# ScalarE takes every bias of the last FFN, VectorE and GpSimd the products with the leaves; the first attention's third subtraction moves up; other early dummy matmuls

## The chip, the cores and the metric

One Trainium2 chip, all eight cores. Each core takes one batch entry (a 128x128 tile of x and a context of 120 rows) and no core sends anything to another. The time is the device time of the slowest core in microseconds (us), and the median of the runs is what counts.

## The reference, cut to what matters

Four residual stages follow each other on x (8 x 128 tokens x 128):

```python
x = x + xattn0(ctx, ctx, layernorm(x))        # 16 heads of 8, 120 keys
x = x + moe0(layernorm(x))                    # 2 shared, 16 routed experts, top 4, gelu
x = x + xattn1(layernorm(x), ctx, mask)       # one head of 128
x = x + ffn1(layernorm(x))                    # below
```

The last one holds three "fast feedforward" nets (q, k, v) of 16 leaves each, 64 hidden units to a leaf, and an attention over their outputs:

```python
leaf = walk of a tree of depth 4 by sign(x @ node_w + node_b)
hidden = relu(x @ w1 + b1) * one_hot(leaf)
out = hidden @ w2 + one_hot(leaf) @ b2
```

and then softmax(q k^T / sqrt(128)) v.

## The kernel before, in words

Every engine has its own program, written out by hand, and semaphores tie them together; an engine runs its list in order. The instruction order in each block is therefore the schedule.

**The start.** TensorE begins with dummy matmuls on a zero tile (`warm`, L534 to L539): five of 512 columns and one of 256, until the load of x has landed and ScalarE has tiled the query weights. Then it folds the query and key weights (L546), transposes the centred x (L551), spreads the layer norm's factor (`RB0`, L554) and makes the queries (`QT0_P`, L557), with dummies of 128, 256 and 384 columns in between. VectorE multiplies the queries by the factor (`qT0`, L408).

**The first attention.** `scores(p)` (L563) gives the scores of four tiles of heads, from which VectorE takes each row's negated maximum (`negmax`, L388); `scoresT_of` (L568) gives the transposed scores, and `less_max(p)` (L575) adds the negated maximum to them in PSUM. ScalarE takes the exponent (`probT`, L313), and `denominators(p)` and `values(p)` (both through `attend`, L582) sum it. The order of these calls is written out: less_max(0), the centred output weights (L619), less_max(1), denominators(0), less_max(2), denominators(1), less_max(3), values(0), values(1), denominators(2), denominators(3), values(2), values(3). VectorE then takes the reciprocal of the denominators (L417) and makes `onT` (L420), which the output product waits for (L639).

**The last FFN.** Its hidden layer has 24 chunks of 128 rows, in six groups of four; groups 0 and 1 are net q, 2 and 3 net k, 4 and 5 net v. Groups 0 and 1 are computed from x ahead of its norm (L710) and VectorE scales them into SBUF (`scaled`, L496); the other four come scaled from TensorE (`ffn_up`, L735) and are read from PSUM. `BY_ACT = (2, 1, 4)`: for these ScalarE adds the bias and takes the relu, one chunk per instruction (`bias_relu`, L355), and GpSimd multiplies by `taken`, the one-hot leaves (L296). `BY_DVE = (0, 3, 5)`: for these VectorE does it all in two instructions of 512 columns, an addition (L507) and a maximum with a product (L511). `taken` is ready after L501. `ffn_down` (L750) multiplies the groups by the second weights in the order 0, 1, 2, 3 and half of 4; then TensorE waits for `qT` (ScalarE, L363) and `kT` (VectorE, L520) and makes the self scores (L776), the rest of 4 and half of 5, the transposition of the probabilities (L780), the rest of 5, and the last product (L784). VectorE's list has `kT` behind its last group.

Of the kernel before, what the change touches and what calls it, by code (L numbers as in the profile page):

```python
# [16 lines left out]
ALU = mybir.AluOpType  # L17
# [4 lines left out]
B, T, D = 8, 128, 128  # L22
# [8 lines left out]
GATE_AT = 2  # L31
NETS, LEAVES, NODES, DEPTH = 3, 16, 15, 4
CH = 8
BY_DVE = (0, 3, 5)
BY_ACT = (2, 1, 4)
RAW = 2
PARTS = 3
EPS = 1e-5
# [18 lines left out]
def build(nc: bass.Bass, x, ctxT, packv, packc, tree, up0, down0, w1, w2, leafb, out):  # L57
    stack = ExitStack()
    with stack:
# [3 lines left out]
        def sem(name):  # L63
            return stack.enter_context(nc.semaphore(name))
# [110 lines left out]
        s_leaf, s_nd, s_right, s_cnt, s_taken = (  # L175
            sem("leaf_step"), sem("node_scores"), sem("node_right"), sem("leaf_counts"), sem("leaves_taken"))
        s_rb3, s_raw, s_scaled = sem("rstd3_taken"), sem("raw_up"), sem("raw_scaled")
        s_fup, s_ba, s_bv, s_hp, s_hv, s_net, s_q, s_k, s_v = (
            sem("ffn_up"), sem("biased_act"), sem("biased_dve"), sem("hidden_pool"), sem("hidden_dve"), sem("net_out"), sem("q_taken"), sem("k_taken"), sem("v_taken"))
        s_ss, s_sm, s_se, s_sr, s_spT, s_sT2, s_so, s_x3f, s_out = (  # L180
            sem("self_scores"), sem("self_max"), sem("self_exp"), sem("self_reciprocal"), sem("self_pT_psum"), sem("self_pT"),
            sem("self_out"), sem("x3_full"), sem("out_ready"))
# [35 lines left out]
        def _(pool):  # L218
# [72 lines left out]
            pool.tensor_scalar(x3full[:, :], xc[3][:, 0:D], xc[3][:, D:DM], p1rec[:, :], ALU.add, ALU.mult).then_inc(s_x3f, 1)  # L291

            pool.wait_ge(s_taken, 1)
            for i, g in enumerate(BY_ACT):
                pool.wait_ge(s_ba, i + 1)
                pool.tensor_tensor(hid[:, 4 * g:4 * g + 4, :], biased[:, 4 * g:4 * g + 4, :], taken_of(g), ALU.mult).then_inc(s_hp, 1)  # L296

        @block.scalar
        def _(act):
            act.dma_start(xw[:, :], x).then_inc(s_x, 16)  # L300
            act.wait_ge(s_x, 16)
            act.activation(wqt[:, :, :], xw[:, None, X_WQ:X_WQ + HD].broadcast_to([128, HEADS, HD]), ACT.Copy).then_inc(s_wqt, 1)
            act.wait_ge(s_ct, 16)
            for j in range(GROUPS):
                act.activation(keys_by[:, j, :], ctxT_sb[:, 0:S2], ACT.Copy, scale=xw[:, X_KQ + j:X_KQ + j + 1]).then_inc(s_keys, 1)
            act.wait_ge(s_x0Tp, 1)
            act.activation(x0T[:, :], X0T_P[:, 0:T], ACT.Copy).then_inc(s_x0T, 1)
            act.wait_ge(s_rb0p, 1)
            act.activation(rb0[:, :], RB0[:, 0:T], ACT.Copy).then_inc(s_rb0, 1)

            for p in range(PER):
                act.wait_ge(s_sT, p + 1)
                act.activation(probT[:, p, :], SCT[p][0:S2, :], ACT.Exp, scale=SCALE).then_inc(s_p, 1)  # L313

            act.wait_ge(s_cvop, 1)
            act.activation(cvoc[:, :], CVO_P[:, :], ACT.Copy).then_inc(s_cvoc, 1)
            for i, dst, kw in ((0, kT1, {"bias": pc[:, C_BK:C_BK + 1]}), (1, vT1, {"bias": pc[:, C_BV:C_BV + 1]})):
                act.wait_ge(s_cp, 2)
                act.activation(dst[:, :], CTXW[:, i * 128:i * 128 + S2], ACT.Identity, **kw).then_inc(s_cpr, 1)
            act.wait_ge(s_xcTp, 1)  # L320
            act.activation(xcT[1][:, :], XT1[:, 0:T], ACT.Copy).then_inc(s_xcT, 1)
            act.wait_ge(s_cp, 4)
            act.activation(aK[:, :], CTXP[:, 0:S2], ACT.Copy).then_inc(s_cpr, 1)
            act.activation(cB[:, :], CTXP[:, 128:128 + S2], ACT.Copy).then_inc(s_cpr, 1)
            act.wait_ge(s_lsh, 1)
            act.activation(lexp[:, :], lshift[:, :], ACT.Exp).then_inc(s_lexp, 1)

            act.wait_ge(s_const, 2)
            act.activation(tiny[:, 1:2], tiny[:, 0:1], ACT.Gelu)
            for i, (c0, c1) in enumerate(GELUS):  # L330
                act.wait_ge(s_up, i + 1)
                act.activation(gelu[:, c0:c1, :].rearrange("p c t -> p (c t)"), UP[i][:, 0:(c1 - c0) * T], ACT.Gelu).then_inc(s_ge, 1)

            act.wait_ge(s_cp, 5)
            act.activation(vo[:, :], CTXP[0:S2, 256:256 + D], ACT.Copy, accum_out=vosum[:, :]).then_inc(s_cpr, 1)
            act.activation(tiny[:, 2:3], tiny[:, 0:1], ACT.Exp)
            act.wait_ge(s_xcTp, 2)
            act.activation(xcT[2][:, :], XT2[:, 0:T], ACT.Copy).then_inc(s_xcT, 1)
            act.wait_ge(s_leaf, 2)
            act.activation(lpart[1][:, :, :], lres[:, :, :], ACT.Copy).then_inc(s_leaf, 1)  # L340
            act.wait_ge(s_ax, 1)
            act.activation(p1[:, :], s1[:, :], ACT.Exp, bias=s1max[:, :]).then_inc(s_ae, 1)
            act.wait_ge(s_apT, 1)
            act.activation(p1T[:, :], P1T_P[0:S2, 0:T], ACT.Copy).then_inc(s_aT, 1)
            act.wait_ge(s_xcTp, 3)
            act.activation(xcT[3][:, :], ZT[:, 0:T], ACT.Copy).then_inc(s_xcT, 1)

            def bias_relu(g):

                if g < RAW:  # L350
                    act.wait_ge(s_scaled, g + 1)
                else:
                    act.wait_ge(s_fup, g - RAW + 1)
                for k in range(4 * g, 4 * g + 4):
                    last = act.activation(biased[:, k, :], scaled[:, k, :] if g < RAW else FUP[g % 4][:, k % 4 * T:(k % 4 + 1) * T], ACT.Relu,  # L355
                                          bias=pc[:, C_B1 + k:C_B1 + k + 1])
                last.then_inc(s_ba, 1)

            for g in BY_ACT:
                bias_relu(g)  # L360

            act.wait_ge(s_net, 1)
            act.activation(qT[:, :], FACC[0][:, 0:T], ACT.Copy, scale=SCALE).then_inc(s_q, 1)  # L363
            act.wait_ge(s_sm, 1)
            act.activation(p2[:, :], SS[:, 0:T], ACT.Exp, bias=smax[:, :], accum_out=p2sum[:, :]).then_inc(s_se, 1)
            act.wait_ge(s_spT, 1)
            act.activation(p2T[:, :], P2T_P[:, 0:T], ACT.Copy).then_inc(s_sT2, 1)

        @block.vector
        def _(dve):  # L370
# [131 lines left out]
                              ALU.is_ge).then_inc(s_taken, 1)  # L502
            scale_raw(1)

            def hidden(g, src):

                dve.tensor_tensor(biased[:, 4 * g:4 * g + 4, :], src, pc[:, C_B1 + 4 * g:C_B1 + 4 * g + 4, None].broadcast_to([128, 4, T]),  # L507
                                  ALU.add).then_inc(s_bv, 1)
                dve.wait_ge(s_bv, BY_DVE.index(g) + 1)
                dve.wait_ge(s_taken, 1)  # L510
                dve.scalar_tensor_tensor(hid[:, 4 * g:4 * g + 4, :], biased[:, 4 * g:4 * g + 4, :], 0.0, taken_of(g), ALU.max, ALU.mult  # L511
                                         ).then_inc(s_hv, 1)

            dve.wait_ge(s_scaled, 1)
            hidden(0, scaled[:, 0:4, :])
            for g in BY_DVE[1:]:
                dve.wait_ge(s_fup, g - RAW + 1)
                hidden(g, FUP[g % 4][:, :].rearrange("p (c t) -> p c t", t=T))
            dve.wait_ge(s_net, 2)
            dve.tensor_copy(kT[:, :], FACC[1][:, 0:T]).then_inc(s_k, 1)  # L520
            dve.wait_ge(s_ss, 1)
# [11 lines left out]
        def _(pe):  # L533
            def warm(count, where=bank[7], width=512):  # L534

                for _ in range(count):
# [1 line left out]
                              stop=True)  # L538

            pe.wait_ge(s_zero, 1)  # L540
            warm(5)
            warm(1, width=256)

            pe.wait_ge(s_x, 16)
            pe.wait_ge(s_wqt, 1)
            pe.matmul(FOLD[:, 0:D], wqt[:, :, :].rearrange("k h e -> k (h e)"),  # L546
                      xw[:, None, X_WK:X_WK + HD].broadcast_to([128, HEADS, HD]), start=True, stop=True).then_inc(s_fold, 1)
            warm(1, width=128)
            pe.wait_ge(s_id, 2)
            pe.wait_ge(s_x0c, 1)  # L550
            pe.transpose(X0T_P[:, 0:T], x0b[:, 0:D], ident[:, :]).then_inc(s_x0Tp, 1)  # L551
            warm(1, width=256)
            pe.wait_ge(s_r0, 1)
            pe.transpose(RB0[:, 0:T], rstd[:, 0:1].broadcast_to([T, 128]), ident[:, :]).then_inc(s_rb0p, 1)  # L554
            pe.wait_ge(s_wqk, 1)
            pe.wait_ge(s_x0T, 1)
            pe.matmul(QT0_P[:, 0:T], wqk[:, :], x0T[:, :], start=True, stop=True).then_inc(s_qp, 1)  # L557
# [60 lines left out]
            pe.wait_ge(s_center, 2)  # L618
            pe.matmul(WOC_P[:, :], pv[:, V_WO:V_WO + 128], center[:, :], start=True, stop=True).then_inc(s_wocp, 1)  # L619
            less_max(1)  # L620
            denominators(0)
            less_max(2)
            denominators(1)
            less_max(3)
            values(0)
            values(1)
            denominators(2)
            denominators(3)
            values(2)
            values(3)  # L630
# [89 lines left out]
            pe.wait_ge(s_xn, 2)  # L720
            pe.matmul(NODE[0:NETS * NODES, 0:T], pc[:, C_ND:C_ND + NETS * NODES], xnT[3][:, :], start=True, stop=True).then_inc(s_nd, 1)

            def read(g):

                if g < RAW:
                    pe.wait_ge(s_scaled, g + 1)
                else:
                    pe.wait_ge(*((s_ba, BY_ACT.index(g) + 1) if g in BY_ACT else (s_bv, BY_DVE.index(g) + 1)))

            def ffn_up(g):  # L730
                if g >= 4:
                    read(g - 4)
                for i in range(4):
                    c = 4 * g + i
                    last = pe.matmul(FUP[g % 4][:, i * T:(i + 1) * T], w1_sb[:, c * 128:(c + 1) * 128], xnT[3][:, :],  # L735
# [15 lines left out]

            def ffn_down(g, i0=0, i1=4):
                net = 4 * g // CH
                pe.wait_ge(*((s_hp, BY_ACT.index(g) + 1) if g in BY_ACT else (s_hv, BY_DVE.index(g) + 1)))
                pe.wait_ge(s_w2, 16)
                for k in range(4 * g + i0, 4 * g + i1):
                    last = net_add(net, w2_sb[:, k, :], hid[:, k, :], False, k % CH == CH - 1)
# [10 lines left out]
                net_add(net, ldown[:, net, :], taken[:, net, :], True, False)  # L768
            ffn_up(4)
            ffn_up(5)  # L770
            for g in range(4):
                ffn_down(g)
            ffn_down(4, 0, 2)
            pe.wait_ge(s_q, 1)
# [104 lines left out]
```

## Time and profile before

| | |
|---|---|
| median of 3 runs | 47.44 us (47.44 to 47.59) |
| the profiled execution | 47.43 us |
| its span, slowest core (3) | 45.4 us |
| spans of the eight cores | 43.0 to 45.4 us |
| busy in the span | TensorE 39.0 us (86%), VectorE 24.3, ScalarE 18.0, GpSimd 16.4 |
| DMA | 5.33 MB, all loads landed by half of the span |

The span runs from the first to the last instruction of a core; the profiled time is 2.0 us more, which lies around it. PE is TensorE, PEld its weight loads, DVE VectorE, ACT ScalarE, POOL GpSimd. A group's number of instructions stands behind an x; the time at the start of a timeline's row is counted from the span's start. Where a row says x4, its time reaches from the first start to the last end. A matmul in fp32 leaves two records.

### The profile page before, as it was taken

To read this page: it belongs to the slowest core of one execution; us is meant where nothing else is said; L and a number is where in the kernel's file an instruction comes from. 1 tells how busy PE (TensorE), PEld (TensorE's weight loads), DVE (VectorE), ACT (ScalarE), POOL (GpSimd) and SP (SyncE) were. 2 spreads that over 40 slices of the span, in tenths; PEclk is the share of its full clock that TensorE was granted. 3 is DMA by queue.
4 is the path that set the end of the run, shared out by engine and by line. 5 is a ranking of instruction groups with operands and counts; after the bars stand their busy time and mean duration, and the time that the engine had idled before them with its cause. 6 is when DMAs were issued, how large, how long until landed. Compare 5 with 4: busy or idle time off the path is not lost.

```text
span 45.4 us, 903 instructions; the slowest of 8 cores (43.0 to 45.4 us)
## 1 busy us (share of the span) xinstructions
PE 39.0 (86%) x327; PEld 29.3 (65%) x327; DVE 24.3 (54%) x65; ACT 18.0 (40%) x51; POOL 16.4 (36%) x44
## 2 busy tenths in 40 slices
PE   1999999997999988999999699999992699999400
PEld 1226642976678756999924199788990699987200
DVE  0025120799807346729755565376999998221320
ACT  0949400008560744999942520007696002015000
POOL 4995182000195039892531003500569920000000
PEclk9999999999999999999999999999999999999995
DMA  0222998799999998998300000000000000000001
GB/s 0 64 60 57 198 248 202 157 319 299 307 373 313 314 339 249 325 346 303 130 11 0 0 14 0 7 0 0 0 0 0 0 0 0 0 0 0 0 0 57
DMA packets 1503, 5.33 MB, mean 117 GB/s; under 512 B 175, under 2 KB 860, under 8 KB 1244
## 3 DMA queue, kind: packets, MB, share of 16 engines
q1 hardware_dynamic: 1356, 5.21, 38.6%
q10 hardware_dynamic: 144, 0.08, 0.6%
q8 instruction: 2, 0.03, 0.3%
q14 instruction: 1, 0.01, 0.1%
HBM read 5.22 MB, written 0.07 MB: 116 GB/s over the span
## 4 chain that ended last, share of the span: by engine, by line
PE 72%; DVE 13%; issue 5%; ACT 3%; DVEq 0%
PE bank L750 12%; PE bank L537 8%; PE bank L582 5%; PE bank L661 5%; PE bank L676 5%; PE bank L563 4%; PE bank L710 4%; PE bank L568 4%; DVE biased L507 4%; DVE hid L511 3%; PE bank L575 3%; PE bank L735 2%; PE bank L546 2%; PE bank L557 1%; ACT probT L313 1%
## 5 line engine op out<-in xcount | busy, mean ns | idle before, releaser
L537 PE MATMUL bank<-zero 128*128 128x512 f16 (+3 forms) x18 | 6.4, 458 | 1.0 <-DVE zero L392 1.0
L296 POOL TENSOR_TENSOR hid<-biased,taken 128x512 f32<-128x512 f32 x3 | 3.9, 1307 | 3.6 <-ACT biased L355 3.6
L750 PE MATMUL bank<-hid,w_sb 128*128 128x128 f32 x32 | 3.8, 278 | 1.3 <-DVE hid L511 1.3
L750 PEld LDWEIGHTS bank<-hid,w_sb 128*128 128x128 f32 x32 | 3.6, 192 | 1.5 <-DVE hid L511 1.5
L313 ACT ACTIVATE probT<-bank 120x512 f32<-120x512 f32 x4 | 2.3, 597 | 5.5 <-PE bank L575 5.4
L222 POOL TENSOR_TENSOR rstd<-ve,minushalf 128x1 f32<-128x1 f32 x3 | 1.7, 568 | 7.5 <-DVE ve L376 7.5
L735 PE MATMUL bank<-x3nT,w_sb 128*128 128x128 f32 x32 | 4.3, 283 | 0.0
L735 PEld LDWEIGHTS bank<-x3nT,w_sb 128*128 128x128 f32 x32 | 3.8, 191 | 0.3 <-issue 0.2
L355 ACT ACTIVATE biased<-bank,pc 128x128 f32<-128x128 f32 x8 | 2.3, 362 | 3.9 <-PE bank L735 3.9
L537 PEld LDWEIGHTS bank<-zero 128*128 128x128 f16 x18 | 2.2, 127 | 2.4 <-issue 1.1
L388 DVE TENSOR_REDUCE negmax<-bank 128x4 bf16<-128x480 f32 x4 | 2.4, 649 | 2.1 <-PE bank L563 2.1
L511 DVE SCALAR_TENSOR_TENSOR hid<-biased,taken 128x512 f32<-128x512 f32 x3 | 3.2, 1059 | 0.1
L661 PE MATMUL bank<-x1nT,up_sb 128*128 128x128 f32 x18 | 2.4, 279 | 0.2 <-DVE x1nT L384 0.2
L568 PEld LDWEIGHTS bank<-qT,keys_by 32*120 32x120 f32 x32 | 2.0, 319 | 0.9 <-issue 0.9
L661 PEld LDWEIGHTS bank<-x1nT,up_sb 128*128 128x128 f32 x18 | 2.2, 191 | 0.4 <-issue 0.4
L266 POOL TENSOR_TENSOR downc<-down_sb,downc 128x768 f32<-128x768 f32 (+1 forms) x2 | 2.3, 1158 | 0.1
L750 PE MATMUL bank<-w_sb,hid 128*128 128x128 f32 x16 | 2.3, 275 | 0.0
L710 PE MATMUL bank<-x3cT,w_sb 128*128 128x128 f32 x16 | 2.2, 281 | 0.0
L263 POOL TENSOR_SCALAR downc<-dsum 128x9 f32<-128x9 f32 x1 | 0.3, 279 | 5.2 <-DVE dsum L415 5.2
L710 PEld LDWEIGHTS bank<-x3cT,w_sb 128*128 128x128 f32 x16 | 2.0, 194 | 0.1
L676 PE MATMUL bank<-downc,gated 128*128 128x129 f32 x16 | 2.0, 280 | 0.0
L563 PE MATMUL bank<-keys_by,qT 32*128 32x480 f32 x8 | 2.0, 1083 | 0.1
(185 smaller groups left out, 80.1 us busy)
## 6 DMA issues: line engine op xcount, KB each, us to landing
w_sb<-in_w SPq DMA_DIRECT2D x2, 1536.0 KB, 14.6
down_sb<-in_down SPq DMA_DIRECT2D x1, 576.0 KB, 6.1
up_sb<-in_up SPq DMA_DIRECT2D x1, 576.0 KB, 9.5
pc<-in_packc SPq DMA_DIRECT2D x1, 318.0 KB, 7.1
pv<-in_packv SPq DMA_DIRECT2D x1, 192.0 KB, 2.7
leafb_sb<-in_leafb SPq DMA_DIRECT2D x1, 192.0 KB, 9.5
xw<-in_x ACTq DMA_DIRECT2D x1, 74.0 KB, 2.3
ctxT_sb<-in_ctxT SPq DMA_DIRECT2D x1, 64.0 KB, 2.1
```

The costliest lines, as they stand in the source:

```text
L296: pool.tensor_tensor(hid[:, 4 * g:4 * g + 4, :], biased[:, 4 * g:4 * g + 4, :], taken_of(g), ALU.mult).then_inc(s_hp, 1)
L313: act.activation(probT[:, p, :], SCT[p][0:S2, :], ACT.Exp, scale=SCALE).then_inc(s_p, 1)
L388: dve.tensor_reduce(negmax[:, p, :], SC[p][:, 0:GROUPS * S2].rearrange("t (j k) -> t j k", k=S2), AX.X, ALU.max, negate=True).then_inc(s_n ...
L511: dve.scalar_tensor_tensor(hid[:, 4 * g:4 * g + 4, :], biased[:, 4 * g:4 * g + 4, :], 0.0, taken_of(g), ALU.max, ALU.mult).then_inc(s_hv, 1)
L537: pe.matmul(where[:, 0:width], zero[:, :].broadcast_to([128, 128]), zero[:, :].broadcast_to([128, width]), start=True, stop=True)
L563: pe.matmul(SC[p][:, 0:GROUPS * S2], qT0[32 * p:32 * p + 32, :], keys_by[32 * p:32 * p + 32, :, :].rearrange("d j k -> d (j k)"), start=Tr ...
L568: pe.matmul(SCT[p][0:S2, j * T:(j + 1) * T], keys_by[32 * p:32 * p + 32, j, :], qT0[32 * p:32 * p + 32, :], start=(j == 0), stop=False, ti ...
L661: last = pe.matmul(UP[i][:, (c - c0) * T:(c - c0 + 1) * T], up0_sb[:, c * 128:(c + 1) * 128], src[:, :], start=True, stop=True)
L676: return pe.matmul(Y1[:, 0:DM], src[:, c, :], downc[:, c, :], start=first, stop=last)
L710: done = pe.matmul(FUP[c // 4][:, c % 4 * T:(c % 4 + 1) * T], w1_sb[:, c * 128:(c + 1) * 128], xcT[3][:, :], start=True, stop=True)
L735: last = pe.matmul(FUP[g % 4][:, i * T:(i + 1) * T], w1_sb[:, c * 128:(c + 1) * 128], xnT[3][:, :], start=True, stop=True)
L750: return pe.matmul(FACC[net][:, 0:128], *((w, act) if net < 2 else (act, w)), start=start, stop=stop)
```

## The change

ScalarE adds the bias and takes the relu for all six groups, in the order 2, 0, 1, 3, 4, 5. VectorE multiplies groups 0, 1, 4 and 5 by the leaves, in one plain product each, and GpSimd groups 2 and 3. TensorE's second product takes them in the order 2, 0, 1, 3, then half of 4. In the first attention less_max(2) stands ahead of denominators(0), less_max(3) ahead of denominators(1), and values(0) and denominators(2) change places with values(1) as the diff shows. The first dummies are six of 512 columns; the one of 128 behind the fold goes, the one of 256 becomes 384, and one of 512 is added ahead of the queries.

```diff
-BY_DVE = (0, 3, 5)
-BY_ACT = (2, 1, 4)
+BIASED = (2, 0, 1, 3, 4, 5)
+BY_POOL = (2, 3)
+BY_DVE = (0, 1, 4, 5)
@@ gpsimd
             pool.wait_ge(s_taken, 1)
-            for i, g in enumerate(BY_ACT):
-                pool.wait_ge(s_ba, i + 1)
+            for g in BY_POOL:
+                pool.wait_ge(s_ba, BIASED.index(g) + 1)
                 pool.tensor_tensor(hid[:, 4 * g:4 * g + 4, :], biased[:, 4 * g:4 * g + 4, :], taken_of(g), ALU.mult).then_inc(s_hp, 1)
@@ scalar
-            for g in BY_ACT:
+            for g in BIASED:
                 bias_relu(g)
@@ vector
-            def hidden(g, src):
-
-                dve.tensor_tensor(biased[:, 4 * g:4 * g + 4, :], src, pc[:, C_B1 + 4 * g:C_B1 + 4 * g + 4, None].broadcast_to([128, 4, T]),
-                                  ALU.add).then_inc(s_bv, 1)
-                dve.wait_ge(s_bv, BY_DVE.index(g) + 1)
-                dve.wait_ge(s_taken, 1)
-                dve.scalar_tensor_tensor(hid[:, 4 * g:4 * g + 4, :], biased[:, 4 * g:4 * g + 4, :], 0.0, taken_of(g), ALU.max, ALU.mult
-                                         ).then_inc(s_hv, 1)
-
-            dve.wait_ge(s_scaled, 1)
-            hidden(0, scaled[:, 0:4, :])
-            for g in BY_DVE[1:]:
-                dve.wait_ge(s_fup, g - RAW + 1)
-                hidden(g, FUP[g % 4][:, :].rearrange("p (c t) -> p c t", t=T))
+            dve.wait_ge(s_taken, 1)
+            for g in BY_DVE:
+                dve.wait_ge(s_ba, BIASED.index(g) + 1)
+                dve.tensor_tensor(hid[:, 4 * g:4 * g + 4, :], biased[:, 4 * g:4 * g + 4, :], taken_of(g), ALU.mult).then_inc(s_hv, 1)
             dve.wait_ge(s_net, 2)
             dve.tensor_copy(kT[:, :], FACC[1][:, 0:T]).then_inc(s_k, 1)
@@ tensor, the start
             pe.wait_ge(s_zero, 1)
-            warm(5)
-            warm(1, width=256)
+            warm(6)
...
-            warm(1, width=128)
             pe.wait_ge(s_id, 2)
             pe.wait_ge(s_x0c, 1)
             pe.transpose(X0T_P[:, 0:T], x0b[:, 0:D], ident[:, :]).then_inc(s_x0Tp, 1)
-            warm(1, width=256)
+            warm(1, width=384)
             pe.wait_ge(s_r0, 1)
             pe.transpose(RB0[:, 0:T], rstd[:, 0:1].broadcast_to([T, 128]), ident[:, :]).then_inc(s_rb0p, 1)
+            warm(1)
             pe.wait_ge(s_wqk, 1)
@@ tensor, the first attention
             less_max(1)
+            less_max(2)
             denominators(0)
-            less_max(2)
+            less_max(3)
             denominators(1)
-            less_max(3)
             values(0)
+            denominators(2)
             values(1)
-            denominators(2)
             denominators(3)
@@ tensor, the last FFN
             def ffn_up(g):
                 if g >= 4:
-                    read(g - 4)
+                    pe.wait_ge(s_scaled, g - 3)
...
             def ffn_down(g, i0=0, i1=4):
                 net = 4 * g // CH
-                pe.wait_ge(*((s_hp, BY_ACT.index(g) + 1) if g in BY_ACT else (s_hv, BY_DVE.index(g) + 1)))
+                pe.wait_ge(*((s_hp, BY_POOL.index(g) + 1) if g in BY_POOL else (s_hv, BY_DVE.index(g) + 1)))
...
-            for g in range(4):
+            for g in BIASED[0:4]:
                 ffn_down(g)
```

## Rows read from the trace of the kernel before

**Rows 1.** Span and granted clock of three of the eight cores.
```profile
core 0: 44.0 us, clock 1.000
...
core 3: 45.4 us, clock 0.987
...
core 6: 43.0 us, clock 0.984
```

**Rows 2.** Timeline of TensorE, the scores: core 3, then core 0 (start, length, both us).
```profile
6.24 1.98 PE L563 MATMUL bank<-keys_by,qT 32*128 32x480 f32 x8
8.01 1.93 PE L568 MATMUL bank<-qT,keys_by 32*120 32x128 f32 x32
...
6.26 1.52 PE L563 MATMUL bank<-keys_by,qT 32*128 32x480 f32 x8
7.62 1.04 PE L568 MATMUL bank<-qT,keys_by 32*120 32x128 f32 x32
```

**Rows 3.** Timeline of core 3, the start up to the queries.
```profile
2.24 0.15 PEld L537 LDWEIGHTS bank<-zero 128*128 128x128 f16 x1 [0.28 <-issue]
2.67 0.15 PEld L537 LDWEIGHTS bank<-zero 128*128 128x128 f16 x1 [0.28 <-issue]
3.55 0.77 PE L546 MATMUL bank<-xw,wqt 128*128 128x128 f32 x2
4.21 0.42 PE L551 MATMUL bank<-ident,x0b 128*128 128x128 f32 x1
4.43 0.42 PE L537 MATMUL bank<-zero 128*128 128x256 f16 x1
4.76 0.48 PE L554 MATMUL bank<-ident,rstd 128*128 128x128 f32 x1
5.09 0.77 PE L557 MATMUL bank<-x0T,wqk 128*128 128x128 f32 x2
```

**Rows 4.** Timeline of the first attention: four rows of core 3, the last of core 0.
```profile
10.43 1.10 ACT L313 ACTIVATE probT<-bank 120x512 f32<-120x512 f32 x2 [4.88 <-PE bank L575]
11.17 0.43 PE L582 MATMUL bank<-probT,ones 120*32 120x128 f32 x8 [0.28 <-ACT probT L313]
11.53 0.43 PE L575 MATMUL bank<-identh,negmax 128*120 128x128 f16 x4
12.00 1.32 ACT L313 ACTIVATE probT<-bank 120x512 f32<-120x512 f32 x2 [0.47 <-PE bank L575]
...
7.81 2.35 DVE L388 TENSOR_REDUCE negmax<-bank 128x4 bf16<-128x480 f32 x4 [1.60 <-PE bank L563]
```

**Rows 5.** Timeline of core 3, the last FFN from the end of its first product.
```profile
30.98 1.14 ACT L355 ACTIVATE biased<-bank,pc 128x128 f32<-128x128 f32 x4 [3.87 <-PE bank L735]
...
32.30 2.00 PE L735 MATMUL bank<-x3nT,w_sb 128*128 128x128 f32 x16
...
32.49 1.28 ACT L355 ACTIVATE biased<-scaled,pc 128x128 f32<-128x128 f32 x4 [0.38 <-DVE scaled L496]
33.68 1.11 ACT L355 ACTIVATE biased<-bank,pc 128x128 f32<-128x128 f32 x4
...
34.01 1.55 DVE L511 SCALAR_TENSOR_TENSOR hid<-biased,taken 128x512 f32<-128x512 f32 x1
...
39.49 0.29 DVE L520 COPY kT<-bank 128x128 f32<-128x128 f32 x1 [1.04 <-PE bank L750]
...
39.92 0.46 PE L776 MATMUL bank<-kT,qT 128*128 128x128 f32 x2
```

**Rows 6.** The chain that ended last, core 3 (start, length): the second product.
```profile
35.61 4.29 PE bank L750 x36
```

**Rows 7.** Single lines of the last FFN (ns: shortest, median, longest).
```profile
L355 ACT ACTIVATE biased<-bank,pc x8: 345/364/379, 31.0 to 34.4; 128x128 f32<-128x128 f32 x8
L355 ACT ACTIVATE biased<-scaled,pc x4: 386/386/402, 32.5 to 33.4; 128x128 f32<-128x128 f32 x4
...
L296 POOL TENSOR_TENSOR hid<-biased,taken x3: 1157/1158/1606, 32.3 to 35.0; 128x512 f32<-128x512 f32 x3
...
L511 DVE SCALAR_TENSOR_TENSOR hid<-biased,taken x3: 693/933/1550, 34.0 to 37.8; 128x512 f32<-128x512 f32 x3
```

More of the change, by code:

```diff
@@ L177, in build @@
         s_rb3, s_raw, s_scaled = sem("rstd3_taken"), sem("raw_up"), sem("raw_scaled")
-        s_fup, s_ba, s_bv, s_hp, s_hv, s_net, s_q, s_k, s_v = (
-            sem("ffn_up"), sem("biased_act"), sem("biased_dve"), sem("hidden_pool"), sem("hidden_dve"), sem("net_out"), sem("q_taken"), sem("k_taken"), sem("v_taken"))
+        s_fup, s_ba, s_hp, s_hv, s_net, s_q, s_k, s_v = (
+            sem("ffn_up"), sem("biased"), sem("hidden_pool"), sem("hidden_dve"), sem("net_out"), sem("q_taken"), sem("k_taken"), sem("v_taken"))
         s_ss, s_sm, s_se, s_sr, s_spT, s_sT2, s_so, s_x3f, s_out = (
@@ L721, in _ @@
             pe.matmul(NODE[0:NETS * NODES, 0:T], pc[:, C_ND:C_ND + NETS * NODES], xnT[3][:, :], start=True, stop=True).then_inc(s_nd, 1)
[L723 to L728, printed above, removed]
             def ffn_up(g):
                 if g >= 4:
-                    read(g - 4)
+                    pe.wait_ge(s_scaled, g - 3)
                 for i in range(4):
```

## The prediction

> **What bounds the kernel now.** I read the spans of the cores first, because the time is that of the slowest. They differ by more than this change could be expected to move: 45.4 us on core 3, 44.0 on core 0, 43.0 on core 6 [rows 1]. All cores run the same list, so I looked for the place where they part, in TensorE's timeline. The first scores start at 6.24 on core 3 and at 6.26 on core 0, but the eight records take 1.98 us and 1.52, and the 32 of the transposed scores 1.93 and 1.04 [rows 2]. So core 3 goes through the scores at half the pace and core 0 changes pace within the first of the two groups. The transposed scores start at 8.01 and 7.62 and end at 9.94 and 8.66: 1.28 apart, and with the subtraction behind them nearly the whole 1.4 between the spans. The dummies start 0.43 us apart [rows 3], which for 512 columns is 1.2 GHz. Core 0 is at 2.4 GHz from about 7.2, core 3 only from about 10. The column of the granted clock [rows 1] does not tell the cores apart here (1.000 and 0.987, core 6 at 0.984 is the quickest), so I go by the pace of equal work. **The slowest core is the one whose clock rose last.** What TensorE did before: gaps for the landing of x, for the centred x, for the factor and for the queries.
>
> Then I read the chain of waits of core 3 and the timelines of its two changed stages. In the first attention TensorE stands still for 0.28 us until the first exponent is there, and only later does ScalarE stand still for 0.47 until the third subtraction is done [rows 4]. In the last FFN TensorE has its first product out at 34.30 and starts the second at 35.61, because group 0 is first in its order and VectorE needs two instructions for it, the second of 1.55 us ending at 35.57 [rows 5]. From there it works without a gap for 4.29 us to the self scores [rows 6], so those 1.3 us are lost to the end.
>
> **The last FFN, worked out.** Four activations from PSUM take 1.11 to 1.14 us, one alone 0.36, so they follow each other at 0.25 to 0.26; four from SBUF take 1.28 with 0.39 for one, so 0.30 [rows 5, 7]. ScalarE starts group 2 at 30.98 as now, group 0 four steps later at 32.02 (its scaled tile is there at 30.8), group 1 at 33.21, group 3 at 34.40, group 4 at 35.40, group 5 at 36.40, ending at 37.51. The first products of groups 2 to 5 are out by 34.30, so nothing else holds ScalarE. GpSimd does group 2 from 32.27 to 33.43 as now, and group 3 from 35.6 to 36.8 at 1.16 (1.6 at worst) [rows 7]. VectorE's product of two SBUF tiles is not in the trace as a plain one; the nearest is L511, the same sizes and the same second operand, 0.69 without GpSimd beside it and 1.55 with it all the way [rows 7]. I take 0.69, since by the times above GpSimd is busy beside at most one of the four: group 0 is ready at 34.05, group 1 at 35.22, group 4 at 37.3 to 37.5, group 5 at 38.24. TensorE needs 4.29 / 36 x 8 = 0.95 us per group [rows 6]. It takes group 2 from 34.25, group 0 from 35.2, group 1 from 36.15, group 3 from 37.1, half of 4 from 38.05, and is through at 38.5. Every group is there before its turn, group 3 by 0.3 us. `kT` needs net k (38.1) and stands behind group 5 on VectorE (38.24), so it ends at 38.53; `qT` on ScalarE stands behind the last bias, 37.8, covered. The self scores started 0.14 after `kT` (39.49 + 0.29 to 39.92 [rows 5]), so 38.67 in place of 39.92: **1.25 us gained**. The bound from TensorE alone is 1.4. From below: if VectorE's last product costs 1.55, 0.86 of it goes, and 0.4 stays. The removed additions and the waits of VectorE are off the path; the simpler wait of ffn_up names the same semaphore and value, so it is worth nothing. Late next is ScalarE's chain of 24, then TensorE itself, and these are 0.2 apart. The tail behind the self scores waits on the same four steps as now and moves along.
>
> One page speaks against this part. The trace has four bias and relu activations in 1.11 to 1.28 us. The Trainium skill, "ScalarE: Activation LUTs", section "Rules for kernel authors", says to do relu and add on VectorE and to budget about 0.3 us for each ACTIVATE with a bias operand and about 0.83 ns per element. By that, an estimate from the page, 24 of 128 columns would be 9.7 us in place of the 6.5 of my sum, and the self scores would start about 3.2 us later than I have them.
>
> **The first attention.** less_max(2) moves into the idle 0.28 us. On core 3 it fits at once. On a core that has reached full pace the maxima are the limit: four in 2.35 from 7.81 [rows 4], so the third is there at 9.57 and the subtraction starts only some 0.15 us ahead of where denominators(0) started (core 3's gap again: the first exponent starts the same time after the first subtraction on each). It takes 0.36 (11.17 to 11.53 is one such block [rows 4]). So the work behind moves up by 0.15 at least and 0.36 at most, and ScalarE's later exponents come sooner than they are needed. The count of blocks stays. I take **0.2**. The other changes of order only follow the exponents; at nothing, since TensorE stays busy, and the bound if one has to wait for the third or fourth exponent is the gap of 0.28, which would give the 0.2 back. The projection behind needs `onT` and moves along.
>
> **The dummies.** Pace at 1.2 GHz: 0.43 for 512 columns. The sixth dummy grows from 256 to 512 columns and ends at about 3.53, where the fold starts at 3.55 anyway [rows 3]: nothing, 0.1 on a core where x lands early. The removed 128 and the grown 384 leave the factor's transposition at 4.76, since that waits for GpSimd. A transposition occupies 0.22 (4.21 to 4.43), so the new dummy of 512 runs from 4.97 to 5.40 and the queries, now at 5.09, start at 5.40: **0.31 us lost** at 1.2 GHz [rows 3]. In exchange about 0.4 us of TensorE's idle time ahead of the scores is filled with work. On core 0 the same kernel reached 2.4 GHz at 7.2, and this was with those gaps. I take it that with them filled no core stays at 1.2 GHz until 10, and that the slowest is then like core 0. That is worth 1.4 us. Of the 0.31, half is made good, since 0.31 us less of the scores is done at 1.2 GHz before the rise and is done afterwards in half the time: 0.15 against. **Net 1.26 us.** The bounds: 0.31 lost where the clock still rises at 10, 2.4 - 0.3 = 2.1 gained if every core came out like core 6.
>
> The trace shows the rise at different moments on cores with the same list. The Trainium skill, "TensorE: Matmul & The Clock Gate", section "What's actually happening", has it that the default is throttled, that activity releases the throttle, and that the moment differs from run to run; by that page the penalty of the start is under 1% of a typical kernel, which here would be under 0.45 us in place of the 1.4 between cores 3 and 0.
>
> **Sum.** 1.25 + 0.2 + 1.26 = 2.7 us off the profiled 47.43 (span 45.4 and 2.0 around it), that is **44.7 us**. The profiled run is 0.01 from the median of 47.44, so it needs no correction. The loads stay hidden: all landed by half of the span, and their users move up by 1.5 us at most before the second FFN.
>
> **Rivals.** *The clock still rises late on some core.* With eight cores one bad case is enough. For it: core 3 saw only a little less work than core 0 before 7 us and rose 3 us later, so the border is near and I cannot place it from one execution. Against: the filled gaps are larger than that difference. Time: 47.43 + 0.31 - 0.28 - 1.25 = 46.2. Chance 0.18.
>
> *VectorE and GpSimd hold each other up.* For it: VectorE's L511 takes 1.55 beside GpSimd, and GpSimd's own 1.6 [rows 7]. Against: after group 3 GpSimd has no work left, by about 36.8. Price: the last product at 1.55, tail gain 0.39. Time: 47.43 - 1.26 - 0.2 - 0.39 = 45.6. Chance 0.07.
>
> *ScalarE becomes the bound and the kernel slower.* Its 24 activations would not overlap but cost up to 0.402 each, the longest row [rows 7]: 30.98 + 9.65 = 40.63, then 0.04 + 0.69 + 0.29 + 0.14 to the self scores at 41.8, 1.87 later than now. 47.43 + 1.87 - 1.26 - 0.2 = 47.8. It decides from 0.39 us per activation on. Against: twelve of them ran in 3.8 us in this trace, with a wait of 0.38 in it. Chance 0.03. The budget for an ACTIVATE in the Trainium skill ("ScalarE: Activation LUTs", "Rules for kernel authors"), an estimate of 0.41 us each from its figures, would be enough for it.
>
> *The change doesn't do what it says:* the order of waits leaves the hole of 1.3 us (group 3 late on GpSimd instead of group 0), and only front gains remain, 46.0. Chance 0.04.
>
> **Numbers.** The forecast has 0.68 (its own range 44.2 to 45.2, by the clock rising some tenths sooner or later and the bounds of the attention), the rivals 0.18, 0.07, 0.04 and 0.03. The range has to reach to 46.2 to leave out no more than 2 in 10: 44.2 to 46.2. A measurement of this kernel can tell about 0.3% (0.15 us) from no change. All cases but the ScalarE one are beyond that on the quick side: faster 0.95, same 0.02, slower 0.03.
>
> **What would show it.** In the new profile: no core with 1.9 us for the 32 transposed scores, spans of the cores within about 1.2 us; queries at 5.4 on a core at 1.2 GHz; the first denominators right behind the third subtraction; six groups of biases in 6.5 us; TensorE's wait ahead of the second product under 0.1 us and none over 0.3 until the self scores. The forecast is wrong if a core still shows both score groups at half pace, or if activations come more than 0.3 us apart, or if `kT` waits for a product longer than 1 us.

## The result, and the profile after

The changed kernel takes **44.09 us** (median of 4 runs, 43.88 to 44.27) against 47.44 for the kernel before beside it (47.39 to 47.59): a ratio of 0.9295, 95% interval 0.9245 to 0.9346. That is 3.35 us less. The forecast was 2.7 us less, 44.7 us, with a range from 44.2: the direction and the three places of the gain were right, the size was not, and the measured time lies 0.11 us below the range. The profiled execution took 44.09 us, with a span of 42.1 us on its slowest core. Some executions below are over 1.5% above the fastest of their kernel; the ratios leave them out, and where a median contains them they are named beside it.

Spans of the quickest and of the slowest core:

```profile
core 0: 41.4 us, clock 0.998
...
core 3: 42.1 us, clock 0.985
```

All eight lie within 0.7 us of each other, against 2.4 us before [rows 1]. Timeline of TensorE, the scores on core 3, the slowest, and on core 0:

```profile
5.38 0.64 PE L547 MATMUL bank<-x0T,wqk 128*128 128x128 f32 x2
6.40 1.20 PE L553 MATMUL bank<-keys_by,qT 32*128 32x480 f32 x8
7.43 1.04 PE L558 MATMUL bank<-qT,keys_by 32*120 32x128 f32 x32
...
5.83 1.09 PE L553 MATMUL bank<-keys_by,qT 32*128 32x480 f32 x8 [0.22 <-DVE qT L409]
6.74 1.05 PE L558 MATMUL bank<-qT,keys_by 32*120 32x128 f32 x32
```

The queries start at 5.38 on core 3 in place of 5.09 [rows 3], which is the price of the new dummy. But no core needs 1.9 us for the transposed scores any more [rows 2]: core 3 changes pace early in the first group of scores, core 0 ahead of it.

The chain that ended last on core 3 (start, length), its pieces in the last FFN:

```profile
29.02 6.55 ACT biased L356 x24
...
35.60 0.69 DVE hid L509
36.29 0.21 DVE kT L511
...
36.64 0.46 PE bank L759 x2
```

In the last FFN the chain now runs through ScalarE's 24 activations. The timeline of core 3 there:

```profile
30.04 2.45 ACT L356 ACTIVATE biased<-scaled,pc 128x128 f32<-128x128 f32 x8
...
30.35 2.00 PE L718 MATMUL bank<-x3nT,w_sb 128*128 128x128 f32 x16
31.42 0.69 DVE L509 TENSOR_TENSOR hid<-biased,taken 128x512 f32<-128x512 f32 x1 [0.91 <-ACT biased L356]
...
32.19 3.76 PE L733 MATMUL bank<-hid,w_sb 128*128 128x128 f32 x32
32.37 3.19 ACT L356 ACTIVATE biased<-bank,pc 128x128 f32<-128x128 f32 x12
...
33.58 1.16 POOL L297 TENSOR_TENSOR hid<-biased,taken 128x512 f32<-128x512 f32 x1 [2.11 <-ACT biased L356]
34.57 0.72 DVE L509 TENSOR_TENSOR hid<-biased,taken 128x512 f32<-128x512 f32 x1 [1.36 <-ACT biased L356]
```

TensorE goes from its first product to its second without a wait, where it had stood for 1.3 us; and 12 activations from PSUM in 3.19 us are 0.26 to 0.27 each, though a single record lasts 0.36 to 0.45: they overlap.

Where the 3.3 us of span came from, core 3 against core 3. In the kernel before, the first less_max and the output product of core 3, then the first less_max of core 0:

```profile
9.87 0.53 PE L575 MATMUL bank<-identh,negmax 128*120 128x128 f16 x4
...
15.34 0.46 PE L639 MATMUL bank<-cvoc,onT 128*128 128x129 f32 x2
...
8.62 0.40 PE L575 MATMUL bank<-identh,negmax 128*120 128x128 f16 x4
```

In the changed kernel the first less_max of core 3 starts at 8.43 (below) against 9.87, 1.44 earlier; from there to the output product (13.39) 4.96 us against 5.47, 0.51 less; from the start of the last eight chunks of the first product (L718 at 30.35, L735 at 32.30 before [rows 5]) to the self scores 6.29 against 7.62, 1.33 less. The stretch in between is equal (16.96 us both times).

### The profile page after: what moved, and what is told of

The parts are those of the page before. It is cut to its first block, busy times and chain, and to the rows that moved or that the text cites. A ratio compares the mean times of both kernels' runs of the same rounds, so it can differ in the third digit from the quotient of the medians.

```text
span 42.0 us, 910 instructions; the slowest of 8 cores (41.4 to 42.1 us)
## 1 busy us (share of the span) xinstructions
PE 36.9 (88%) x327; PEld 28.3 (67%) x327; DVE 21.0 (50%) x63; ACT 20.9 (50%) x63; POOL 14.8 (35%) x43
## 2 busy tenths in 40 slices
DMA packets 1504, 5.34 MB, mean 127 GB/s; under 512 B 175, under 2 KB 860, under 8 KB 1244
## 4 chain that ended last, share of the span: by engine, by line
PE 60%; ACT 17%; DVE 13%; issue 3%; DVEq 0%
ACT biased L356 16%; PE bank L528 10%; PE bank L651 5%; PE bank L666 5%; PE bank L572 5%; PE bank L700 5%; DVE negmax L389 4%; PE bank L733 3%; PE bank L553 3%; PE bank L718 3%; PE bank L565 2%; DVE hid L509 2%; PE bank L536 1%; PE bank L690 1%; PE bank L767 1%
## 5 line engine op out<-in xcount | busy, mean ns | idle before, releaser
L528 PE MATMUL bank<-zero 128*128 128x512 f16 (+1 forms) x18 | 7.0, 492 | 1.0 <-DVE zero L393 1.0
L356 ACT ACTIVATE biased<-bank,pc 128x128 f32<-128x128 f32 x16 | 4.3, 391 | 3.9 <-PE bank L718 3.9
L718 PE MATMUL bank<-x3nT,w_sb 128*128 128x128 f32 x32 | 4.3, 283 | 0.0
L509 DVE TENSOR_TENSOR hid<-biased,taken 128x512 f32<-128x512 f32 x4 | 2.8, 699 | 3.0 <-ACT biased L356 3.0
L297 POOL TENSOR_TENSOR hid<-biased,taken 128x512 f32<-128x512 f32 x2 | 2.3, 1159 | 5.3 <-ACT biased L356 5.3
L718 PEld LDWEIGHTS bank<-x3nT,w_sb 128*128 128x128 f32 x32 | 3.8, 191 | 0.3 <-issue 0.2
L356 ACT ACTIVATE biased<-scaled,pc 128x128 f32<-128x128 f32 x8 | 2.4, 404 | 0.0
L733 PEld LDWEIGHTS bank<-w_sb,hid 128*128 128x128 f32 x16 | 2.0, 191 | 0.0
L452 DVE TENSOR_TENSOR gated<-gelu,bank 128x256 f32<-128x256 f32 x4 | 1.4, 415 | 1.1 <-ACT gelu L333 1.1
```

The costliest lines, as they stand in the source:

```text
L509: dve.tensor_tensor(hid[:, 4 * g:4 * g + 4, :], biased[:, 4 * g:4 * g + 4, :], taken_of(g), ALU.mult).then_inc(s_hv, 1)
L528: pe.matmul(where[:, 0:width], zero[:, :].broadcast_to([128, 128]), zero[:, :].broadcast_to([128, width]), start=True, stop=True)
L733: return pe.matmul(FACC[net][:, 0:128], *((w, act) if net < 2 else (act, w)), start=start, stop=stop)
```

## The experiments

Beside each of them the kernel before took 47.4 to 47.5 us. The changed kernel was timed beside the kernel before alone (44.09 us), so differences between it and a run below are differences between sets of runs. Where the spans of a kernel's cores fall into two groups, a core of the upper one is called late; every such core in a profiled execution went through the first scores at half pace throughout (1.98 us).

### The dummy matmuls

**u_dummies**: the changed kernel with the old dummies.

```diff
-            warm(6)
+            warm(5)
+            warm(1, width=256)
...
+            warm(1, width=128)
             pe.wait_ge(s_id, 2)
...
-            warm(1, width=384)
+            warm(1, width=256)
...
-            warm(1)
             pe.wait_ge(s_wqk, 1)
```

> The changed kernel with the dummy matmuls of before. Theory (the slowest core is the one whose TensorE clock rose last, and the dummies bring that rise forward from about 10 us to 6.7): 45.5 us, some core again with 1.9 us for the 32 transposed scores, its first less_max at about 9.9 instead of 8.4. Rival (the moments of the rise came out well in the one profiled execution, the dummies have nothing to do with it): 44.0 to 44.3 us.

Measured: 45.45 us (45.21 to 45.66), ratio to the kernel before 0.9583 (0.9552 to 0.9615). The theory holds. Spans of cores 0 and 3, and TensorE's timeline of the scores on them:

```profile
core 0: 41.7 us, clock 1.000
...
core 3: 43.4 us, clock 1.000
```

```profile
5.83 1.09 PE L554 MATMUL bank<-keys_by,qT 32*128 32x480 f32 x8 [0.22 <-DVE qT L409]
6.74 1.05 PE L559 MATMUL bank<-qT,keys_by 32*120 32x128 f32 x32
...
6.13 1.98 PE L554 MATMUL bank<-keys_by,qT 32*128 32x480 f32 x8
7.90 1.93 PE L559 MATMUL bank<-qT,keys_by 32*120 32x128 f32 x32
```

The cores fall into two kinds with nothing between: 41.4 to 42.3, and 43.2 to 43.6. In the profiled execution the three of the second kind (cores 2, 3 and 5) had both score groups at half pace. Each of its six executions had at least one core of the second kind, 17 of 48 in all. The kernel before has late cores in the same way: of its 33 executions beside these experiments, 32 had a core of 44.9 us or more (82 of 264 cores), and the one that had none took 45.92 us.

**only_dummies**: the kernel before with the new dummies alone, the same diff the other way.

> The kernel before with the new dummy matmuls alone. Theory (clock): 47.4 - 1.4 = 46.0 us, no core over 1.25 us for the transposed scores. Rival (no effect on the clock, queries 0.3 later): 47.7 us.

Measured: 45.80 us (45.69 to 45.93), ratio 0.9666 (0.9639 to 0.9693), and no core over 44.0 in five executions. It is worth 1.6 us alone, and 1.4 when taken out of the changed kernel. The kernel before took about the same, 45.92 us, in its one execution without a late core: what the dummies do is to make that the rule.

**no_512**: the changed kernel without the new dummy ahead of the queries; **first_old**: with the old first dummies.

```diff
# no_512
-            warm(1)
             pe.wait_ge(s_wqk, 1)
# first_old
-            warm(6)
+            warm(5)
+            warm(1, width=256)
```

> The changed kernel without the new dummy of 512 columns ahead of the queries. Theory A (every filled gap helps, this one is the largest new piece, and without it TensorE has a gap of 0.1 and 0.3 us less to do before the scores): some cores late again, up to 45.7 us, in at least some executions. Theory B (the wider first dummies are enough): queries 0.3 earlier on cores at 1.2 GHz and no late core, 43.9 us.

> The changed kernel with the old first dummies (five of 512, one of 256 columns), so a gap of 0.2 us ahead of the fold. Theory A (the whole filling is needed): late cores again, 45.2 to 45.7 us. Theory B (the 512 ahead of the queries is what does it): 44.1 us.

Measured: no_512 43.93 us (seven executions: 43.77 to 44.06, but two of 45.55 and 45.58, each with one core of 43.4 or 43.5). first_old 45.47 us (six executions: five of 45.41 to 45.80, each with a late core or two, 6 of 48 in all, and one of 44.03). The mean granted clock of each of these late cores is 1.000. Theory A holds for first_old; for no_512 it came in two executions of seven. Core 1 of no_512 in its profiled execution (43.4 us) took 1.98 and 1.93 us for the two groups of scores, half pace throughout; its core 3 (41.4 us) 1.09 and 1.05.

So of the two pieces taken out singly, the 256 columns more in the gap ahead of the fold matter more. The 512 ahead of the queries cost about 0.15 us in an execution without a late core. Whether they make a late core rarer is not shown: two executions of seven had one without them, and 4 of 44 of all kernels with them. What the change from 128 and 256 to 384 columns does alone was not run.

**shift_256** and **fill_more**: work moved into, or added in, the wait behind the queries.

```diff
# shift_256, ahead of and behind the queries
-            warm(1)
+            warm(1, width=256)
...
-            warm(1, width=384)
+            warm(1)
# fill_more, the second of these alone
```

> The changed kernel with 256 columns instead of 512 in the dummy ahead of the queries and 512 instead of 384 in the one behind them, where TensorE waits for VectorE anyway. Theory (filling is what matters, filling in a wait is free): queries 0.2 earlier on a core at 1.2 GHz, 43.9 to 44.0 us, and no late core. Rival (the filling is now just short): 43.9 in most executions and 45.5 in some, as without the 512.

> The changed kernel with 512 instead of 384 columns in the dummy behind the queries alone. Theory: it lies in a wait, so 44.1 us as the changed kernel, and no late core. Rival (more work ahead of the scores brings the rise forward again): 43.9 us or less.

Measured: shift_256 44.06 us (43.80 to 44.15), ratio 0.9296 (0.9247 to 0.9344); fill_more 44.24 us (44.14 to 44.32), 0.9338 (0.9302 to 0.9375). No late core in eleven executions. Neither is better than the changed kernel beyond the noise; the 0.1 that shift_256 was to win is not resolved.

### The first attention

**u_attention**: the changed kernel with the old order.

```diff
             less_max(1)
-            less_max(2)
             denominators(0)
-            less_max(3)
+            less_max(2)
             denominators(1)
+            less_max(3)
             values(0)
-            denominators(2)
             values(1)
+            denominators(2)
             denominators(3)
```

> The changed kernel with the first attention's old order. Theory (0.4 us like for like: one subtraction of 0.36 moved off the path, one alternation between kinds of matmul saved, no wait for the fourth exponent, less 0.2 by the wait for the third maximum): 44.5 us, 5.3 us from the first less_max to the output product instead of 5.0. Rival (0.2 us as predicted, and the other 0.3 was the late clock of the old core 3): 44.3 us, 5.15 us.

Measured: 44.51 us (44.44 to 44.57), ratio 0.9389 (0.9363 to 0.9415). The timelines of TensorE in this stage, both on a core 3 that was at full pace. With the old order, u_attention:

```profile
8.40 0.41 PE L565 MATMUL bank<-identh,negmax 128*120 128x128 f16 x4
8.93 0.39 PE L565 MATMUL bank<-identh,negmax 128*120 128x128 f16 x4
9.59 0.43 PE L572 MATMUL bank<-probT,ones 120*32 120x128 f32 x8 [0.28 <-ACT probT L314]
9.95 0.43 PE L565 MATMUL bank<-identh,negmax 128*120 128x128 f16 x4
10.31 0.42 PE L572 MATMUL bank<-probT,ones 120*32 120x128 f32 x8
10.66 0.43 PE L565 MATMUL bank<-identh,negmax 128*120 128x128 f16 x4
11.03 0.65 PE L572 MATMUL bank<-probT,vpad 120*32 120x128 f32 x16
11.49 0.72 PE L572 MATMUL bank<-probT,ones 120*32 120x128 f32 x16
12.03 0.62 PE L572 MATMUL bank<-probT,vpad 120*32 120x128 f32 x16
12.58 0.49 PE L622 MATMUL bank<-center,pc 128*128 128x129 f32 x2
```

With the new order, the changed kernel:

```profile
8.43 0.40 PE L565 MATMUL bank<-identh,negmax 128*120 128x128 f16 x4
8.95 0.95 PE L565 MATMUL bank<-identh,negmax 128*120 128x128 f16 x8
9.83 0.43 PE L572 MATMUL bank<-probT,ones 120*32 120x128 f32 x8
10.19 0.43 PE L565 MATMUL bank<-identh,negmax 128*120 128x128 f16 x4
10.55 0.43 PE L572 MATMUL bank<-probT,ones 120*32 120x128 f32 x8
10.79 0.40 PE L572 MATMUL bank<-probT,vpad 120*32 120x128 f32 x8
11.01 0.40 PE L572 MATMUL bank<-probT,ones 120*32 120x128 f32 x8
...
12.21 0.49 PE L622 MATMUL bank<-center,pc 128*128 128x129 f32 x2
```

Counted from the first less_max, the first denominators start 0.21 later (1.40 against 1.19), because the moved subtraction waits for the third maximum; but from there to L622 it is 2.38 us in place of 2.99. Of these 0.61, 0.36 is the block that left (9.95 to 10.31), which with the 0.21 makes a net 0.15; 0.11 is that the second denominators are followed by values instead of a subtraction (10.31 to 10.66 against 10.55 to 10.79); 0.10 is the wait for the fourth exponent, for the two denominators from 11.49 took 0.54, while calls of this kind behind each other take 0.22 each.

**att_lm2**: only less_max(2) stays ahead of denominators(0). **att_lms**: both subtractions stay, values(1) ahead of denominators(2).

```diff
# att_lm2
-            less_max(3)
             denominators(1)
+            less_max(3)
             values(0)
-            denominators(2)
             values(1)
+            denominators(2)
# att_lms
-            denominators(2)
             values(1)
+            denominators(2)
```

> The changed kernel where of the attention's new order only less_max(2) ahead of denominators(0) is kept; less_max(3) is behind denominators(1) again and the values and denominators stand as before. Theory (most of the 0.4 is the moved subtraction and the alternation that it saves): 44.2 us, 5.1 us from the first less_max to the output product. Rival (the earlier less_max(3) and so the earlier fourth exponent make the gain): 44.4 us, 5.3 us.

> The changed kernel with both less_max moved up, but values(1) ahead of denominators(2) as before. Theory (the order of values and denominators is worth nothing once the exponents are early): 44.1 us and 4.96 us from the first less_max to the output product. Rival (it carries a part of the gain): 44.2 us and 5.05.

Measured: att_lm2 44.25 us (44.14 to 44.47, and one of 46.24 with a late core) and 5.06 us from the first less_max to the output product (8.36 to 13.42); att_lms 44.12 us (43.99 to 44.24, and one of 45.41 with a late core), ratio 0.9312 (0.9274 to 0.9350), and 4.96 us (8.56 to 13.52), as the changed kernel (8.43 to 13.39). With the old order it was 5.35 (8.40 to 13.75). These stretches are the same to 0.01 on all eight cores of each run, but for one core of att_lm2 that waited for a load. So less_max(2) brings 0.29, less_max(3) 0.10, and the order of the values nothing.

The two denominators in question, on core 3 of att_lm2, then of att_lms:

```profile
11.14 0.72 PE L572 MATMUL bank<-probT,ones 120*32 120x128 f32 x16
11.68 0.62 PE L572 MATMUL bank<-probT,vpad 120*32 120x128 f32 x16
...
10.55 0.62 PE L572 MATMUL bank<-probT,ones 120*32 120x128 f32 x16
10.99 0.62 PE L572 MATMUL bank<-probT,vpad 120*32 120x128 f32 x16
```

From start to start it is 0.54 with less_max(3) in its old place and 0.44 with it moved up, in the same order of values and denominators: the 0.10 of less_max(3) is the wait for the fourth exponent.

### The last FFN

**u_ffn**: the changed kernel with the old split. The diff is the one ahead of the prediction, its last FFN part alone, reversed.

> The changed kernel with the old split of the last FFN. Theory (1.3 us of waiting of TensorE ahead of its second product, nothing else): 45.4 us, and TensorE waits 1.3 us there. Rival (the three parts share one gain, since with an earlier front a load or GpSimd becomes late): under 45.0 us.

Measured: 45.58 us (45.34 to 45.80), ratio 0.9617 (0.9585 to 0.9648), 1.49 more than the changed kernel. The wait ahead of the second product, in TensorE's timeline on its slowest core:

```profile
30.75 2.00 PE L734 MATMUL bank<-x3nT,w_sb 128*128 128x128 f32 x16
34.05 3.84 PE L749 MATMUL bank<-hid,w_sb 128*128 128x128 f32 x32 [1.30 <-DVE hid L511]
```

The wait is 1.30 us, and from L734 to the self scores (38.37) it is 7.62 us against 6.29 in the changed kernel, 1.33. The other 0.16 of the difference between the two medians does not lie in this stage. On core 3 of the same execution (43.6 us) the first less_max starts at 8.57, 0.14 later than in the changed kernel, since its clock rose later in the first scores (1.29 us for them against 1.20). The slowest core, 2, was slowest for another reason. It had full pace from the first scores on, and then stood still in front of the first matmul behind the attention, for a load of weights:

```profile
12.61 0.49 PE L631 MATMUL bank<-center,pc 128*128 128x129 f32 x2 [0.98 <-DMA pc<-in_packc]
```

So the rival has something in it: with the earlier front a load can become late. The load of `pc` is issued at 3.9 us and lands 5.3 to 7.3 us later on the cores of the changed kernel's trace, 8.7 later on this one, while core 0 of the changed kernel needs it at 11.53. TensorE waited for it on this core, for 0.25 us on core 0 of u_dummies and for 0.16 on a core of att_lm2; on no core of the kernel before or of the changed kernel in their profiled executions.

**old_split_order**: u_ffn, in which only TensorE's order changes. **order_0123**: the changed kernel with TensorE's old order.

```diff
# old_split_order
-            for g in range(4):
+            for g in (2, 0, 1, 3):
                 ffn_down(g)
# order_0123
-            for g in BIASED[0:4]:
+            for g in range(4):
                 ffn_down(g)
```

> The kernel of the run before with the old split of the last FFN, in which only TensorE takes the groups in the order 2, 0, 1, 3 instead of 0, 1, 2, 3. Theory (the loss was TensorE's wait for the group that comes late on VectorE, whoever computes what): group 2 is there at the start, one wait of about 0.4 us is left ahead of group 0 and little ahead of 3; 44.6 us against 45.5. Rival (VectorE's two instructions per group and its hold-up beside GpSimd bound the stage, so the order is worth nothing): 45.4 us.

> The changed kernel in which TensorE takes the groups of the last FFN in the old order 0, 1, 2, 3. Theory (with the new split group 0 is ready at 32.11, just when TensorE comes free at 32.19, so the order no longer matters at the start, but group 1 is ready only at 33.21, when TensorE is through with 0 at 33.15): within 0.1 us of the changed kernel, 44.1 to 44.2 us. Rival (the order is what brings the gain): over 44.6 us.

Measured: old_split_order 44.61 us (44.39 to 44.64), 0.97 less than u_ffn; order_0123 44.11 us (44.06 to 44.13, and two of 45.38 and 45.73 with a late core each), ratio 0.9308 (0.9268 to 0.9348), the same as the changed kernel. Timeline of old_split_order on its slowest core:

```profile
30.34 2.00 PE L734 MATMUL bank<-x3nT,w_sb 128*128 128x128 f32 x16
...
32.04 1.55 DVE L511 SCALAR_TENSOR_TENSOR hid<-biased,taken 128x512 f32<-128x512 f32 x1
32.18 1.06 PE L749 MATMUL bank<-hid,w_sb 128*128 128x128 f32 x8
...
33.65 2.94 PE L749 MATMUL bank<-hid,w_sb 128*128 128x128 f32 x24 [0.42 <-DVE hid L511]
...
37.07 0.46 PE L775 MATMUL bank<-kT,qT 128*128 128x128 f32 x2
```

TensorE fills all but 0.42 of the 1.3 us with group 2 and then waits for group 0. From L734 to the self scores it is 6.73 us, where u_ffn has 7.62, the changed kernel 6.29 and order_0123 6.34. So there were two ways to nearly the same end: with the old split the order alone brings two thirds, with the new split the order no longer matters.

## Why the prediction was right or wrong, point by point

**What bounds the kernel.** Right. That the slowest core is the one whose clock rose last was read from the pace of equal work on two cores, and two kernels that differ in the dummies alone bear it out both ways (45.45 against 44.09, 45.80 against 47.42).

**The sum.** 1.25 + 0.2 + 1.26 = 2.7 us against 3.35. In the trace of core 3 the stages show 1.33, 0.51 and 1.44, together 3.28. Of the 0.51, 0.12 belongs to the clock: core 3 of before was still slow in its first less_max, and core 0 of before took 5.34 us for the same stretch instead of 5.47. So, like for like, the last FFN brought 1.33 (forecast 1.25), the attention 0.39 (0.2) and the dummies 1.56 (1.26).

**The dummies: the term that was most too small.** It was 1.4, "the slowest is then like core 0", less 0.15. Taken out of the changed kernel the dummies are worth 1.36, alone 1.62, by the trace 1.56. Core 3 started its first less_max at 8.43, where core 0 of before (8.62) plus 0.15 would have been 8.77: its pace had already changed at the beginning of the scores, not in the middle of them, so "like core 0" was too late a rise. The prediction could not place the moment of the rise from one execution, as it says itself. That the queries start 0.3 later and half of it is made good agrees with no_512 (44.09 against 43.93). The Trainium skill, "TensorE: Matmul & The Clock Gate", section "What's actually happening", has it that the throttle is released by activity. That agrees with these runs: with more of the gaps filled, fewer cores are late (17 of 48 with the old dummies, 6 of 48 with the old first ones, 2 of 56 without the 512, 4 of 352 in all kernels with the new ones). The "under 1%" of a typical kernel from the same section does not: the late rise cost 1.6 of 47.4 us, over 3%.

**The first attention: the step that failed.** The term was 0.2, and like for like it is 0.42 (44.51 to 44.09; 0.39 in the trace), more than the upper bound of 0.36. The moved block itself was weighed rightly: it delays the first denominators by 0.21 and is gone behind them (0.36), a net 0.15, which was the lower bound. What failed is that the other changes of order were put "at nothing, since TensorE stays busy", with a wait for an exponent only as a loss. TensorE had not stayed busy: it had waited 0.10 us for the fourth exponent, and the earlier less_max(3) took this wait away. The trace of the kernel before had it already, on core 3, where the last two denominators take 0.54 from start to start:

```profile
13.07 0.72 PE L582 MATMUL bank<-probT,ones 120*32 120x128 f32 x16
13.61 0.62 PE L582 MATMUL bank<-probT,vpad 120*32 120x128 f32 x16
```

And "the count of blocks stays" is true, but a block costs less where its like follows: 0.24 us instead of 0.35 for the second denominators, another 0.11.

**The last FFN.** Right to 0.1 by the trace: the self scores come 6.29 us after the last part of the first product started, forecast 6.37. The 24 activations took 6.55 us (forecast 6.53), each of VectorE's products 0.69 to 0.72 (0.69), GpSimd's group 3 1.16. Group 3's slack, put at 0.3, was enough. The prediction gave two things together as the cause, group 0's place in the order and VectorE's two instructions for it. The two runs on the order bear it out: curing either one alone takes away most of the wait.

**The rivals.** The late clock is rare but not gone: among the 44 executions of all kernels with exactly these dummies, 4 had one late core (43.3 to 44.3 us, their other cores at most 42.3), and took 45.4 to 46.2 us. None was among the changed kernel's own four. No trace of these four executions was kept, so that their clock rose late is read from the span alone. VectorE and GpSimd did not hold each other up, but they were hardly at work together (VectorE's products took 0.72 at most, GpSimd overlapping them by under 0.2); beside GpSimd in u_ffn VectorE's L511 still took 1.54, so the price in this rival was real and the new split avoids it. ScalarE's activations overlap, 24 in 6.55 us, so its rival is refuted. The estimate of 9.7 us for them, from the Trainium skill, "ScalarE: Activation LUTs", section "Rules for kernel authors", does not agree with that either. But ScalarE's chain is now the one that the end hangs on. The last rival did not come: there is no wait ahead of the second product.

**The loads.** "The loads stay hidden" holds for the profiled execution of the changed kernel. It had been argued from the loads for the second FFN; the load that comes closest is `pc`, behind the first attention, and in u_ffn it cost one core 0.98 us.

**The range.** Its lower end of 44.2 lies 0.5 under the forecast, while the upper bounds that the text itself had worked out (0.36 for the attention, 2.1 for the dummies, 1.4 for the FFN) would have given 43.6 together. All three terms came out low, by 0.1, 0.2 and 0.3, and together that put the time outside.

**What stays open.** How often the changed kernel has a late core: 4 of 44 is over several kernels, and no run here varied the filling finely enough to say how much is needed. How often the load of `pc` comes late. And only in part explained is the 0.16 by which undoing the FFN part cost more than its stage shows.

## What to carry to other kernels

When cores with the same program differ in span, compare the pace of one identical group of matmuls on the slowest and the quickest before anything else; the gaps at the very start can cost more than any stage behind them. When a block moves, count what it delays where it arrives, what it leaves behind, and then the neighbours: which wait it ends further on, and whether blocks of one kind now stand behind each other. When the front of a kernel gets quicker, look which load is needed first. When an engine waits for the first of several independent groups, the order in which it takes them is the cheapest thing to try: one line brought 0.97 us of the 1.5.

## What the runs showed of the hardware that was not expected

In u_dummies a core either has TensorE at full pace from the first scores on (1.09 us for them, five cores of the profiled execution) or not before they are over (1.98 us, three cores), and no span lay between 42.3 and 43.2 us. The kernel before, with the same dummies, also has the case between (1.52 to 1.56 us on cores 0, 4 and 7). The view of the granted clock shows 1.000 for both kinds (cores 0 and 3 of u_dummies, 41.7 and 43.4 us), so it does not reveal it. The same eight-record call of denominators takes 0.36 us from start to start with a subtraction behind it and 0.22 to 0.24 with another such call behind it.
